# Self loops merged per node: 256 edge columns instead of 288, and one 512-wide product for both values of the edge sort

## What was changed

The self loops leave the edge list: C2 becomes 256 and the 32,768 edges fill it. A node's own loop is computed per node from the table and merged at the end with the sums carried over partition borders, by a max, an exp and two scaled sums; then comes the merge with the node's segment, as before. Three more things change. In the sort, the products take the 0/1 matrix of places as weights, and a right side of 2 x 256 columns that carries dst and src as values, so that one 512-wide matmul takes the place of two 288-wide ones. The histogram of segment ends goes from the first expert group to the end of the segment sum. And a segment's destination values, which before came along with the gathered rows, are scattered by POOL, 25 indirect DMAs, to the places of the segments' first edges in a zeroed DRAM tensor and loaded back as one tile.

```diff
-E2, C2 = 32768, 288
+E2, C2 = 32768, 256
-PASS_AT, PREFIX_AT, COLUMNS_AT, STEPS = (None, 0, 216), 10, 32, 176
+PASS_AT, PREFIX_AT, COLUMNS_AT, STEPS = (None, 0, 200), 10, 32, 160
+COUNT_AT = PASS_AT[2] + COLUMNS_AT + STEPS + 4
-PIECES = ((0, 48), (48, 96), (96, 144), (144, 192), (192, 240), (240, 272), (272, 288))
+PIECES = ((0, 48), (48, 96), (96, 144), (144, 192), (192, 208), (208, 240), (240, 256))
...
 # SP
+            store_y(0)
+            sp.wait_ge(begin_out, 16 * T)
+            sp.dma_start(begin, firsts[0:P * C2, :].rearrange("(p c) f -> p c f", p=P)).then_inc(begin_in, 16)
+            with sp.Fori(1, GROUPS) as g:
+                store_y(g)
...
 # POOL, ahead of the gathers of L531 and L536
+            gp.wait_ge(begins_ready, 1)
+            gp.wait_ge(tab2_ready, 1)
+            for t in range(T):
+                gp.indirect_dma_start(firsts, at_index(begini, t), HT[:, t, GH:2 * GH], None).then_inc(begin_out, 16)
             gp.wait_ge(tab2_out, 16)
...
 # ACT
             moe(GROUPS - 1, 4, lambda: piece(GROUPS - 2))
+            piece(GROUPS - 1)
             moe(GROUPS, 1)
-            piece(GROUPS - 1)
...
 # PE, a column of the sort
-                    by_dst = lhs[c % RING][:, 0:P] if n == 0 else of_dst[bunch][:, :, c % BUNCH]
-                    by_src = lhs[c % RING][:, P:2 * P] if n == 0 else of_src[bunch][:, :, c % BUNCH]
-                    mm(B[6][:, 0:C2], by_dst, rhs[c % RING], start=(c == 0), stop=(c == C2 - 1), skip_group_check=True)
-                    mm(B[7][:, 0:C2], by_src, rhs[c % RING], start=(c == 0), stop=(c == C2 - 1),
+                    by_place = lhs[c % RING] if n == 0 else of_edge[bunch][:, :, c % BUNCH]
+                    mm(B[6][:, :], by_place, rhs[c % RING], start=(c == 0), stop=(c == C2 - 1),
                        skip_group_check=True).then_inc(perm_used, 1)
...
 # PE, in the steps of the segment sum
+                counted = j - COUNT_AT - 2
+                if 0 <= counted < C2 // BUNCH:
+                    histogram(counted)
+                if counted == C2 // BUNCH + 1:
+                    prefix(5, T)
...
 # PE, experts
-            moe(0, 4, counting=True)
-            prefix(5, T)
-            for g in range(1, GROUPS):
+            for g in range(GROUPS):
                 moe(g, 4)
...
 # DVE, a column of the sort in pass 0, and in passes 1 and 2
-                    ts(lhs[c % RING][:, 0:P], iota[:, 0:P], K0[:, c:c + 1], DST_OFF[:, c:c + 1], ALU.is_equal, ALU.mult)
-                    ts(lhs[c % RING][:, P:2 * P], iota[:, 0:P], K0[:, c:c + 1], SRC_OFF[:, c:c + 1], ALU.is_equal, ALU.mult)
-                    ts(rhs[c % RING], iota[:, 0:C2], K1[:, c:c + 1], None, ALU.is_equal).then_inc(perm_ready, 1)
+                    ts(lhs[c % RING], iota[:, 0:P], K0[:, c:c + 1], None, ALU.is_equal)
+                    to_columns(c)
+            def to_columns(c):
+                ts(rhs[c % RING][:, 0:C2], iota[:, 0:C2], K1[:, c:c + 1], DST_OFF[:, c:c + 1], ALU.is_equal, ALU.mult)
+                ts(rhs[c % RING][:, C2:2 * C2], iota[:, 0:C2], K1[:, c:c + 1], SRC_OFF[:, c:c + 1],
+                   ALU.is_equal, ALU.mult).then_inc(perm_ready, 1)
             def choose(n, b):
-                v(tt(of_edge[e % 2], which, over(place16), ALU.is_equal))
                 if b >= 2 or n == 2:
                     ve.wait_ge(perm_used, RING + n * C2 + BUNCH * (b - 1))
-                v.go(tt(of_dst[e % 2], of_edge[e % 2], over(dst16), ALU.mult))
-                tt(of_src[e % 2], of_edge[e % 2], over(src16), ALU.mult).then_inc(place_ready, 1)
+                tt(of_edge[e % 2], which, place16[:, some].unsqueeze(1).to_broadcast([P, P, BUNCH]),
+                   ALU.is_equal).then_inc(place_ready, 1)
             def spread(n, c):
                 ve.wait_ge(perm_used, n * C2 + c + 1)
-                ts(rhs[c % RING], iota[:, 0:C2], K1[:, c:c + 1], None, ALU.is_equal).then_inc(perm_ready, 1)
+                to_columns(c)
...
 # DVE, in the steps of the segment sum after pass 2: counted() makes the histogram's inputs,
 # eight columns in a step, and then the rows of the segments' ends and beginnings
+                if j > COUNT_AT:
+                    next(counting, None)
...
 # DVE, after batch norm
-            for b in range(C2 // BUNCH):          # the histogram's inputs, and the ends
-                ...
+            v(tt(loop, HT[:, :, 0:GH], HT[:, :, GH:2 * GH], ALU.add))
+            v(stt(loop, loop, 0.2, loop, ALU.mult, ALU.max))
             ve.wait_ge(head_in, 16)
+            ve.wait_ge(begin_in, 16)
...
 # DVE, at the end, ahead of the merge with the segments' ends
             ve.wait_ge(corr_in, 16)
+            shares_of(1, carried[:, :, 0:GH], loop)
+            shrink(carried, mine)
+            v.go(tt(by_head(nodes2), by_head(HT[:, :, 2 * GH:ROW2]), over_experts(other), ALU.mult))
+            v.join()
+            v.go(tt(carried[:, :, GH:2 * GH], carried[:, :, GH:2 * GH], other, ALU.add))
+            v.go(tt(carried[:, :, 2 * GH:ROW2], carried[:, :, 2 * GH:ROW2], nodes2, ALU.add))
+            v(cp(carried[:, :, 0:GH], most))
             ve.wait_ge(nodes_in, 16 * T)
+            v(tt(nodes[:, :, 0:GH], nodes[:, :, 0:GH], by_node(reached), ALU.mult))
+            v(tt(nodes[:, :, 0:GH], nodes[:, :, 0:GH], by_node(unreached), ALU.add))
+            shares_of(2, nodes[:, :, 0:GH], carried[:, :, 0:GH])
+            shrink(nodes, mine)
+            shrink(carried, other)
```

More of the change, by code:

```diff
@@ L102, in columns_at, with columns_of @@
     return range(C2 * first // STEPS, C2 * min(STEPS, max(0, at + 1 - COLUMNS_AT)) // STEPS)
+def columns_of(first, last):
+    return range(C2 * first // SHARES, C2 * last // SHARES)
 def tiles_in_pairs(eng, work):
@@ L157, in build @@
         RQ = sb("RQ", [P, 8208])
-        RR = sb("RR", [P, 11232])
+        RR = sb("RR", [P, 11264])
         RT = sb("RT", [P, 6400])
@@ L189, in build @@
         X2T = XN[:, :, :].rearrange("p t d -> p (t d)").rearrange("p (k n) -> p k n", k=KT)
-        of_place = [cut(RT, 4992 + 512 * s, 512).bitcast(F16).rearrange("p (k c) -> p k c", c=BUNCH) for s in range(2)]
-        of_tile = [cut(RT, 6016 + 100 * s, 100).bitcast(F16).rearrange("p (k c) -> p k c", c=BUNCH) for s in range(2)]
+        of_place = [cut(RT, 5120 + 512 * s, 512).bitcast(F16).rearrange("p (k c) -> p k c", c=BUNCH) for s in range(2)]
+        of_tile = [cut(RT, 6144 + 100 * s, 100).bitcast(F16).rearrange("p (k c) -> p k c", c=BUNCH) for s in range(2)]
         EW1 = cut(RQ, 0, NE, KT * FE).rearrange("p e (k n) -> p e k n", k=KT)
@@ L201, in build @@
         which, of_edge, of_chunk = bunches[0], bunches[1:3], bunches[3:5]
-        of_dst, of_src = ([cut(RR, start + 512 * i, 512).bitcast(F16).rearrange("p (k c) -> p k c", c=BUNCH)
-                           for i in range(2)] for start in (4096, 5120))
-        dst16, src16 = (cut(RR, 9836 + C2 // 2 * i, C2 // 2).bitcast(F16) for i in range(2))
         place16 = cut(RR, 9472, C2 // 2).bitcast(F16)
@@ L211, in build @@
         own, ad, esc = (cut(RR, 7424 + 192 * i, 48, GH) for i in range(3))
+        begin = cut(RR, 8384, C2, GH)
         drop = cut(RR, 8000, 48, 2 * GH)
@@ L216, in build @@
         blank = cut(RR, 6400, T + 1, ROW2)
-        FLG = cut(RR, C2 * (ROW2 + 3 * GH), 2, C2)
+        FLG = cut(RR, 10368, 2, C2)
         nodes = cut(RR, 0, T, ROW2)
@@ L225, in build @@
         ring_s = [cut(RT, 768 + D * b, D) for b in range(2)]
-        lhs = [cut(RT, 5376 + P * s, P).bitcast(F16) for s in range(RING)]
-        rhs = [cut(RR, 10240 + C2 // 2 * s, C2 // 2).bitcast(F16) for s in range(RING)]
+        lhs = [cut(RT, 5376 + P // 2 * s, P // 2).bitcast(F16) for s in range(RING)]
+        rhs = [cut(RR, 10240 + C2 * s, C2).bitcast(F16) for s in range(4)]
+        rhs += [cut(RT, 5760 + C2 * s, C2).bitcast(F16) for s in range(RING - 4)]
         ROWS = [cut(RT, D * s, D) for s in range(16)]
@@ L283, in build @@
         headi, corri = sb("headi", [P, 1], I32), sb("corri", [P, 1], I32)
-        endi = sb("endi", [P, T], I32)
+        endi, begini = sb("endi", [P, T], I32), sb("begini", [P, T], I32)
         small = sb("small", [P, 256])
@@ L383, in _ @@
                 if name == "dst":
-                    sp.wait_ge(padded, 6)
+                    sp.wait_ge(padded, 5)
                 a = A[name]
@@ L390, in _ @@
             sp.dma_start(recs.rearrange("(p c) f -> p (c f)", p=P), RT[:, 0:CH * 4]).then_inc(recs_zeroed, 16)
+            sp.dma_start(firsts[0:P * C2, :].rearrange("(p c) f -> p (c f)", p=P), RT[:, 0:C2 * GH]).then_inc(recs_zeroed, 16)
             x = A["x"]
@@ L430, in _, with store_y @@
             sp.dma_start(table2.rearrange("(t p) f -> p t f", p=P), HT).then_inc(tab2_out, 16)
-            with sp.Fori(0, GROUPS) as g:
+            def store_y(g):
                 for e in range(NE):
@@ L497, in _ @@
                              pattern=[[KR, HEADS], [0, DH]], channel_multiplier=-1).then_inc(consts, 1)
-            gp.wait_ge(padded, 6)
```

(164 more changed lines are left out.)

28 lines of the change are left out of this document (8 added, 20 removed).

## The computation

```python
xn = layernorm(x)
x = x + gnn(xn, src, dst, edge_weight) + mix(xn)     # segment sum over edges; attention + MLP
# ffn(layernorm(x)):
loops = arange(M)                                    # M nodes
src, dst = concat([edge_index[0], loops]), concat([edge_index[1], loops])
e = leaky_relu(a_src[src] + a_dst[dst], 0.2)         # 4 heads
ee = exp(e - segment_max(e, dst)[dst])
alpha = ee / (segment_sum(ee, dst)[dst] + 1e-16)
agg = segment_sum(h[src] * alpha, dst) + b_gat
scores = layernorm(agg).mean(over heads)             # 4 experts; softmax of the top 2 = gates
x = x + sum over experts of gate * (gelu(x @ W1[e] + b1[e]) @ W2[e] + b2[e])
```

## The kernel as it stood

| what | value |
|---|---|
| median of 3 runs | 1843.04 us (1840.52 to 1845.14) |
| the profiled execution's own time | 1842.48 us |
| its span in the profile | 1840.7 us |
| busy PE / DVE / ACT / POOL | 1333.8 / 1111.4 / 504.7 / 1195.6 us |
| chain that ended last | PE 50%, DVE 17%, DMA 11%, POOL 10%, issue 7% |

### Profiler output for the unedited kernel

One profiled execution on the slowest core, in us unless ns is written; L12 is line 12 of the kernel. 1 busy time (PEld: TensorE's weight loads), 2 busy tenths in 40 slices (PEclk: granted clock), 3 DMA queues, 4 the chain that ended last, 5 costly groups with the idle time before them and its releaser, 6 DMA issues.

```text
span 1840.7 us, 21473 instructions
## 1 busy us (share of the span) xinstructions
PE 1333.8 (72%) x5703; PEld 892.5 (48%) x5703; DVE 1111.4 (60%) x3287; ACT 504.7 (27%) x982; POOL 1195.6 (65%) x1174
## 2 busy tenths in 40 slices
PE   0009882999995677787677777672889999999218
PEld 0007531666664355555345555451666665667103
DVE  7984538888895777777677776528542012222348
ACT  0004321121220333343333333312312323333111
POOL 2577777777776777777877777700277777777320
PEclk9999855999998599999779999975599999999655
DMA  5001200000000233333333333550011212222642
GB/s 134 6 2 42 86 2 2 2 2 3 2 3 21 86 101 98 95 102 97 87 97 98 97 100 95 91 115 0 9 21 45 56 44 57 57 63 65 220 113 70
DMA packets 103040, 114.36 MB, mean 62 GB/s; under 512 B 41499, under 2 KB 86429, under 8 KB 102941
## 3 DMA queue, kind: packets, MB, share of 16 engines
q0 software_dynamic: 43744, 62.42, 14.3%
q1 hardware_dynamic: 49124, 45.79, 7.7%
q10 hardware_dynamic: 10072, 4.97, 1.0%
HBM read 87.63 MB, written 25.47 MB: 61 GB/s over the span
## 4 chain that ended last, share of the span: by engine, by line
PE 50%; DVE 17%; DMA 11%; POOL 10%; issue 7%; ACT 3%; DVEq 1%; ACTq 0%; POOLq 0%; SPq 0%
DMA RT<-table,POSI 10%; PE bank L949 9%; PE bank L936 9%; POOL RT L526 8%; PE bank L882 7%; PE bank L861 5%; PE bank L870 4%; PE bank L850 3%; PE bank L851 3%; DVE X L1606 2%; PE bank L827 2%; PE bank L791 2%; PE bank L789 1%; ACT RT L636 1%; POOL RR L545 1%
## 5 line engine op out<-in xcount | busy, mean ns | idle before, releaser
L526 POOL DMA_INDIRECT RT<-table,POSI x440 | 468.5, 1065 | 140.7 <-issue 82.0
L516 POOL DMA_INDIRECT recs<-RS,POSI x392 | 404.6, 1032 | 175.5 <-issue 123.6
L882 PE MATMUL bank<-RT 128*128 128x256 f32 x880 | 328.6, 463 | 159.6 <-ACT RT L636 70.2
L536 POOL DMA_INDIRECT RR<-table,SRCSI x288 | 286.4, 994 | 90.4 <-issue 90.4
L636 ACT ACTIVATE RT<-RR,RS 128x128 f32<-128x128 f16 x440 | 230.1, 525 | 372.2 <-PE bank L882 367.0
L882 PEld LDWEIGHTS bank<-RT 128*128 128x128 f32 x880 | 152.6, 215 | 266.3 <-ACT RT L636 179.5
L936 PE MATMUL bank<-XN,RQ 128*128 128x512 f32 (+1 forms) x448 | 184.9, 561 | 5.7 <-ACT RT L673 5.4
L949 PE MATMUL bank<-RQ,RT 128*128 128x256 f32 x800 | 176.3, 380 | 0.0
L850 PE MATMUL bank<-RR 128*128 128x288 f16 x576 | 162.0, 296 | 11.2 <-DVE RR L1334 9.8
L1334 DVE TENSOR_SCALAR RR<-iota,K 128x288 f16<-128x288 f16 x576 | 149.6, 300 | 28.6 <-PE bank L851 27.5
L949 PEld LDWEIGHTS bank<-RQ,RT 128*128 128x128 f32 x800 | 152.0, 191 | 26.4 <-issue 7.1
(11 more groups left out here) (354 smaller groups left out, 1896.6 us busy)
## 6 DMA issues: line engine op xcount, KB each, us to landing
RT<-table,POSI POOLq DMA_INDIRECT x440, 2.8
recs<-RS,POSI POOLq DMA_INDIRECT x392, 2.1
y_dram<-ring_n SPq DMA_DIRECT2D x24, 256.0 KB, 2.2
y_dram<-ring_t SPq DMA_DIRECT2D x24, 256.0 KB, 2.2
RR<-table,SRCSI POOLq DMA_INDIRECT x288, 2.3
RQ<-in_L_ffn_W SPq DMA_DIRECT2D x2, 2048.0 KB, 11.9
RQ<-y_dram SPq DMA_DIRECT2D x8, 512.0 KB, 8.6
RR<-y_dram SPq DMA_DIRECT2D x8, 512.0 KB, 7.1
```

What stands on the lines that cost most here:

```text
L516: gp.indirect_dma_start(recs, at_index(POSI, c), REC[:, c, :], None).then_inc(scattered[h], 16)
L526: gp.indirect_dma_start(ROWS[j % 16], None, table1, at_index(POSI, j)).then_inc(slot[j % 16], 16)
L536: gp.indirect_dma_start(G[:, c, :], None, table2, at_index(SRCSI, c)).then_inc(rows2_in[h], 16)
L882: mm(B[j // 2 % 4][:, 0:D], SW[j % 8], ROWS[j % 16], start=(j % 2 == 0), stop=(j % 2 == 1)).then_inc(seg_done, 1)
```

## A guess before measuring

POOL was taken to bound the edge scatters, the segment sum and, after the change, the experts. The terms -2 (segment sum's end), -25 (experts) and +1 (end) summed to -26 us: 1817 us, between 1802 and 1838.

## Measured

Faster: a run takes 2.6% less time than it did.

The changed kernel takes 1795.79 us (median of 4 runs, 1792.56 to 1797.33) against 1841.78 us in the same session: ratio 0.9744, 95% interval 0.9729 to 0.9759, 46 us less. The profiled execution has a span of 1790.8 us.

A forecast was written before the change was run, and what follows sets the result against it.

The forecast's parts named there:

- Which engine limits each stage: Whole kernel: POOL's scatters outlast the MLP, POOL bounds the segment sum and, once the histogram leaves, the expert stage.
- The segment sum is POOL's: nothing to gain: Segment sum: POOL's 440 gathers take the whole stage, 609 us, so PE time saved by one 512-wide product counts nothing.
- 25 us in the experts: Expert stage: histogram's 26.5 us leave, POOL ends 12 us sooner and becomes the limit; sums leave near 1699, not 1724 us.
- 2 us from the segment sum's end: End of the segment sum: perhaps 2 us gained from work that leaves the stage's end.
- 1 us lost at the end: Kernel's end: loop merge hides behind 25 gathers of segment ends; two more small DVE operations cost 1 us.
- The way to a slower kernel: Segment sum: DVE becomes the limit at 0.35 us per product, costing 70 us, time 1870 us; chance of slower 0.15.

## Looking back

### Why the prediction was wrong: POOL's price for an indirect DMA was taken as a constant

The direction was right and the size was not: 1817 us with 1802 to 1838 was forecast, 1795.8 came, 46 us less instead of 26.

The main cause of the gain is that POOL's queue of indirect DMAs (gathers and scatters by a list of rows) got shorter where it sets the time. Most of it came in the expert stage: from batch norm's first product to the last piece's sums it took 508.9 us before and 472.8 after. PE and its histogram set the end of that stage before; with the histogram alone taken out of the kernel before, the stage was 12 us shorter and POOL's gathers set its end. The other 24 us are mostly POOL's: it lost 32 gathers, which put back alone into the changed kernel cost 38 us from the first scatter to the sums, and got 25 scatters, which let the gathers begin 28 us later, and the gathers that remained came every 1.28 us instead of 1.30. Another 8 to 11 us came in the segment sum, where POOL is the limit in both kernels and its gathers took 1040 ns instead of 1065.

**Which engine limits each stage: right in the main.** The forecast let the MLP's cheaper columns count for nothing, as POOL's scatters last longer than the MLP; PE indeed waited 41 us for them, and 24 us before the change. It held POOL to be the limit of the segment sum; with PE's old load of two weight loads and 576 columns put back, the ratio was 0.9752 (0.9726 to 0.9779) against 0.9744. It held that POOL would become the limit of the experts when the histogram leaves; with the histogram alone left out of the kernel before, only some 17 us (ratio 0.9909, 0.9878 to 0.9940) of the 26.5 that it costs the first expert group arrived, and the last of the 288 gathers set the end of the stage.

**"The segment sum is POOL's: nothing to gain": wrong.** The step took the 440 gathers at the mean of before, 1065 ns, and their count was unchanged. The mean fell to 1040 ns, and with never more than 0.31 us between two of them there is no slack behind it. Between first and last gather the stage took 601.4 us before and 590.3 after; four more kernels with the changed segment sum gave 589.3 to 594.0, and a second one with the old form 598.2. The pair of traces differs by 11 us, the means of these two and five kernels (599.8 and 591.5) by 8. The cause is on DVE: an indirect DMA takes about 0.95 us on POOL where DVE runs nothing beside it, and longer beside an f16 `tensor_tensor` of 128x1024 with both inputs in SBUF. With 128 such operations of no use added to the changed kernel where DVE was idle, a gather beside them took 1148 ns; with 128 `tensor_reduce` of the same length, which have one input, 944. In the trace of before, 63 of the 111 indirect DMAs that met one of the multiplications by src took over 1.02 us, and none of the 313 that met no DVE instruction. The old form of the sort had three such operations for every 8 columns in passes 1 and 2, 216 in all; the new form has one, 64 in all, and the histogram adds 32. In the traces, 238 of the segment sum's 440 gathers met a `tensor_tensor` of this size before and 166 after, at 1.09 and 1.10 us in the mean: their time above 0.95 us fell from 33.9 to 24.3 us, that of the other gathers from 16.6 to 15.2. With two more of these operations per 8 columns, 144 in all, added to the kernel before, it took 1.0062 (1.0039 to 1.0085) of its time, and the gathers 611.3 us instead of 601.4; at that price the 120 that the change removes would be worth some 8 us, an estimate.

**"25 us in the experts": the term was 11 us too small.** POOL's part was put 12 us shorter, with the gathers at their old 1.31 us and the scatters at 1.35. From the moment the table is computed to the last gather issued it was 381.4 us before and 361.0 after, 20 less: 32 gathers fewer took off 42 us, the other 256 came every 1.28 us instead of 1.31 and took off 6, and the 25 scatters, one every 1.27 us, let the gathers begin 28 us later. Of the shorter gather the histogram's operations are a part: 32 gathers met them before, and took 4.8 us more than 0.95 us each; with the histogram alone left out a gather still came every 1.30 us. The last piece's sums went out 9.8 us after the last gather was issued, where 11 had been put, and 25.1 us before the change, when PE's experts came last. POOL did not become the limit alone: PE's last expert group waited for ACT, ACT for a gather issued 20 us ahead of the last one, and the group then ended within 0.2 us of what the last gather had to supply.

**"2 us from the segment sum's end" was 4; "1 us lost at the end" was 6.** Between the last gather and batch norm 15.5 us became 11.5: the copies of the last sort pass, some 2 us, now run inside the stage, and PE and DVE needed 3 us less for the rows that landed last, which took 1 us longer to land. At the end, the two small operations on DVE that had been put at 1 us cost 0.7, but the last rows of segment ends took 10.6 us to land instead of 5.9, in every kernel with the changed end (10.1 to 10.6) and in none with the old (5.8 to 5.9). In the 22 us around it the 352 packets of POOL's DMA queue took 29% of the DMA engines' time, where as many took 4% in the same 18 us of before, while SP's loads of the experts' rows ran beside them in both; why they took longer was not tried.

**The way to a slower kernel did not come.** DVE was to become the limit of the segment sum, which needed 0.35 us for each of its products with values of 256. They stand 0.26 us apart, and POOL waited for nobody. (Its time was added up wrongly, too: 70 us on top of 1817 would be 1887 us, not 1870.)

**What stays open.** The first stretch, up to the last scatter, is 4.7 us shorter in the pair of traces, but five kernels with the same code there ended it between 585.7 and 593.8 us, and three with the old between 590.1 and 590.7: no gain is shown there, and a single profile can't be read closer than 4 us on either side. Gathers of the expert stage that met no DVE instruction took 0.951 us in all three kernels with the old code and 0.943 to 0.946 in the five with the new; why is not known, and 7 ns are 3 us in 440 gathers. What in a DVE operation costs POOL its time was not isolated: one f16 `tensor_tensor` and one `tensor_reduce` were tried, and they differ in what they write as well as in the second input. The seven gathers of the segment sum that met a `tensor_tensor_scan` took up to 3.7 us before and 3.4 after, a cost that the change left where it was.

### What to carry to other kernels

When POOL issues indirect DMAs without a pause, its instruction time is the stage, and that time is not a constant: look at what DVE runs beside it, and take f16 `tensor_tensor` operations with both inputs in SBUF out of that stretch (compare once, and let the values ride in the other factor of the product) before looking at PE. In a stage where two engines end together, price both limits, and do not take a mean of before for a rate that the change itself can move. And a PE saving under a longer POOL queue is worth nothing: the trace shows it as PE's wait at the stage's end.

### What the runs showed of the hardware

128 tensor_tensor operations of 128x1024 f16, both inputs in SBUF, raised POOL's indirect gathers from 944 to 1148 ns and its scatters from 958 to 1116 ns; 128 tensor_reduce operations with one SBUF input, as long and as dense, left them at 944 and 961 ns. The Trainium skill, "SBUF — State Buffer", section "Who interferes with whom", says that a DVE instruction with two SBUF inputs contends with a GpSimd instruction that reads SBUF; the runs agree, if an indirect DMA counts as one for its column of indices in SBUF, which no run here separates. The same section of the Trainium skill infers that tensor_tensor does not hold up descriptor generation, as that needs the write side; for these indirect DMAs the measurement says otherwise, by 0.16 to 0.2 us on each, and it decides.

An f16 tensor_scalar of 256 elements with two scalars from SBUF can be started every 0.26 us on DVE, although each lasts 0.33 us or more in the timeline: the start-to-start distance, not the mean duration of 360 to 373 ns in the list of groups, tells whether DVE keeps up.
